# A second attention that is entered by a quarter batch, with its bf16 parts cut on TensorE and ScalarE

## The chip, the cores and the metric

One core of a Trainium2 chip. The metric is the time of one execution on the device, in microseconds (us), lower is better; the median of several runs is given. The engines are TensorE (PE), VectorE (DVE), ScalarE (ACT), GpSimd (POOL) and SyncE (SP), which only issues DMAs here. Each works through its own instructions in order and waits on semaphores.

## The reference, cut to what matters

Two layers work on x of shape (4, 512, 128) in float32. Layer 0: modulated layer norm, linear attention with rotary embedding, a top-1 mixture of 8 experts. Layer 1: modulated layer norm, differential attention, a top-2 mixture of 8 experts. The change touches how layer 1's attention is entered:

```python
h = _layernorm(x, axis=-1) * (1 + ca) + sa          # per batch row b
qkv = x @ Wqkv                                      # (4, 512, 384)
q = qkv[..., :2 * Hx].reshape(Bx, 2 * NQ, Sx, HD)   # a plain reshape, no transpose
k = qkv[..., 2 * Hx:2 * Hx + G].reshape(Bx, NKV, Sx, HD)
scores = jnp.einsum('bhqd,bhkd->bhqk', q, k) / math.sqrt(HD)   # causal, softmax
```

Since q and k are reshaped without a transpose, one of the 8 key heads of a batch row consists of 64 consecutive tokens. So 128 tokens, one tile, hold everything that two groups of heads need.

## The kernel before, in words

The kernel has two phases, `phase_first` (layer 0) and `phase_last` (layer 1). x stays on chip as 16 tiles of 128 tokens by 128 features, four to a batch row, with token 4p + i in partition p of tile i. Layer 0's experts leave their rows in DRAM (`back_rows`). Phase two begins when they are written (near 129 us).

**Entry of the second attention.** POOL issues 16 indirect DMAs (`rows_back`, line 1555), one a tile. DVE scales each row by its gate, adds it to x and takes the statistics (`first_rows` for batch 0, `scaled_rows`, `added`, `spread` for the others). POOL raises variances to the power -1/2 (`Norm.deviations`, line 111). ACT normalises (`Norm.normalise`, line 123; for batch 0 DVE makes two of the four tiles, line 1682), PE transposes (line 1949), and ACT applies scale and bias and writes the features with a stride of four, which puts the tokens in order (`rows_t`, line 1836). PE then makes queries (two products of 512 tokens, line 1961), keys (1968) and values (1977). All is done by whole batch rows.

**Three bf16 parts.** Queries and keys are cut into three bf16 parts whose sum is the float32 value, so that one bf16 product over 72 rows stands for a float32 one. The high part is a cast by ACT from the bank (`highest`, 1846), DVE makes the remainder (`remainders`, 1637), ACT casts it (`middle`, 1860), and POOL subtracts for the low part (`lowest`, 1502; for batch 0 DVE, 1690). SP writes the parts to DRAM in an order that turns features into heads (`write_part`, 1353 to 1367) and loads them back as 72 rows for two groups at a time (`stage`, 1375: three copies of the queries, keys part by part). `stage(0)` waits for all ten DMAs of batch 0.

**The loop.** There are 32 groups, one per key head and batch row. For a group, PE makes 9 granules of scores (`max_scores`, 1981), from which DVE takes the row maxima (`maximum`, 1709), POOL splits these (`split_maxima`), and SP carries them to where they are rows of the next product. PE then makes the scores with the maxima subtracted (`scores`, 2000), ACT the exponentials (1867), POOL the causal masks (1534), PE the product with the values (2021). Maxima run three groups ahead. The maxima of groups 0 and 1 come before the loop; in step 0 PE and DVE do those of groups 2 and 3; from then on one group a step. The order on every engine is written out by hand: PE's from line 2037, DVE's from 1750, ACT's from 1888, POOL's from 1563, SP's from 1449. `warming` are products whose result nobody reads.

## Time and profile before

| | |
|---|---|
| median of 3 runs | 587.73 us (586.12 to 588.39) |
| span of the profiled execution | 586.0 us; the page gives no other time of it |
| PE busy | 526.7 us, 90% |
| DVE busy | 424.8 us, 72% |
| ACT busy | 328.6 us, 56% |
| POOL busy | 315.5 us, 54% |

The span runs from the first to the last instruction of the profiled execution; the runs' times have what lies around it as well. Where the span is cut into 40 slices, 14.65 us each, the entry lies in slices 9 to 14 (129 to 199 us), the loop from there to slice 28.

### The profile page before, as it was taken

What the parts mean: (1) busy time and instruction counts of PE and PEld (TensorE: products, weight loads), DVE (VectorE), ACT (ScalarE), POOL (GpSimd) and SP (SyncE); (2) the same over time, 40 slices, a digit from 0 to 9 for tenths busy, and PEclk for the clock granted to TensorE, in tenths of its full rate; (3) what the DMA queues carried; (4) which work ended last, traced back from release to release, by engine and by line L of the source; (5) the groups of instructions that cost most, each with busy time, mean ns of one, the idle gap of its engine ahead of it and who ended that gap; (6) DMA issues with size and microseconds to landing.
All of it is one profiled execution on the core that took longest, in us unless ns stands there. A gap on an engine that the chain in (4) does not pass through costs nothing.

```text
span 586.0 us, 13132 instructions
## 1 busy us (share of the span) xinstructions
PE 526.7 (90%) x4044; PEld 374.2 (64%) x4044; DVE 424.8 (72%) x1662; ACT 328.6 (56%) x544; POOL 315.5 (54%) x478
## 2 busy tenths in 40 slices
PE   5989979967489999999999999999998899999960
PEld 5667769965157445444444454445577799999960
DVE  4776736735859899999999999996678454454436
ACT  3854426632573477777777777776630544444423
POOL 3441154417644486566686668666710677777630
PEclk9999989998699899999999999999999899999995
DMA  8500112221671546647634653433850111111115
GB/s 317 221 2 19 55 35 71 71 70 52 126 145 24 122 104 129 126 108 169 153 88 110 154 135 72 93 91 66 299 151 19 45 48 51 49 49 51 43 37 204
DMA packets 90498, 58.21 MB, mean 99 GB/s; under 512 B 72674, under 2 KB 76771, under 8 KB 88615
## 3 DMA queue, kind: packets, MB, share of 16 engines
q1 hardware_dynamic: 81550, 41.18, 28.0%
q0 software_dynamic: 3744, 7.68, 5.1%
q10 hardware_dynamic: 5136, 8.52, 4.1%
q8 instruction: 35, 0.57, 0.4%
q14 instruction: 33, 0.26, 0.2%
HBM read 37.72 MB, written 19.63 MB: 98 GB/s over the span
## 4 chain that ended last, share of the span: by engine, by line
PE 76%; DVE 12%; DMA 4%; issue 3%; ACT 3%; POOL 2%; SPq 0%; ACTq 0%; POOLq 0%; DVEq 0%
PE banks L1167 15%; PE banks L2021 13%; PE banks L2009 12%; PE banks L1995 11%; PE banks L1180 9%; DVE banks L1718 2%; PE banks L1961 1%; PE banks L1154 1%; PE banks L765 1%; DMA f_hg<-scratch_h_rows,r_source 1%; PE banks L366 1%; DMA a_at<-scratch_back_rows,home 1%; PE banks L2109 1%; DVE f_upd L1080 1%; DVE a_rest_ L1637 1%
## 5 line engine op out<-in xcount | busy, mean ns | idle before, releaser
L1718 DVE CUSTOM_DVE_ANT_1 banks<-banks,a_mask 128x480 f32<-128x480 f32 (+14 forms) x480 | 190.0, 459 | 14.7 <-PE banks L1995 12.9
L1867 ACT ACTIVATE a_prob_<-banks 128x1024 f32<-128x1024 f32 x160 | 154.1, 1021 | 48.7 <-PE banks L2009 48.7
L1534 POOL TENSOR_SCALAR_AFFINE_SELECT a_prob_<-a_prob_ 128x512 f32<-128x512 f32 x128 | 80.8, 635 | 67.0 <-ACT a_prob_ L1867 67.0
L1995 PEld LDWEIGHTS banks<-a_k_u_,a_q_u_ 72*128 72x128 bf16 x512 | 64.9, 148 | 64.5 <-DVE a_neg_max_ L1718 31.1
L1995 PE MATMUL banks<-a_k_u_,a_q_u_ 72*128 72x512 bf16 (+15 forms) x512 | 102.4, 291 | 2.4 <-DVE a_neg_max_ L1718 2.4
L1167 PE MATMUL banks<-f_hgt,f_w_now 128*112 128x128 f32 (+1 forms) x808 | 101.2, 277 | 0.0
L2009 PE MATMUL banks<-a_q_u_,a_k_x_ 75*128 75x512 bf16 x320 | 97.4, 386 | 0.4 <-ACT a_prob_ L1867 0.4
L1167 PEld LDWEIGHTS banks<-f_hgt,f_w_now 128*112 128x112 f32 (+1 forms) x808 | 95.6, 184 | 0.0
L978 POOL DMA_INDIRECT f_hg<-scratch_h_rows,r_source x62 | 59.6, 962 | 61.2 <-DVE r_source L299 31.6
L2021 PE MATMUL banks<-a_prob_,a_v_g_ 128*32 128x512 f32 (+3 forms) x1024 | 83.5, 444 | 0.4 <-POOL a_prob_ L1534 0.4
L1718 DVE DVE_READ_ACCUMULATOR2_ANT a_neg_max_<- 128x1 f32 x512 | 72.3, 143 | 0.0
L1180 PE MATMUL banks<-w,f_hidt 112*128 (+1 forms) x496 | 66.2, 277 | 0.0
L1180 PEld LDWEIGHTS banks<-w,f_hidt 112*128 112x128 f32 (+1 forms) x496 | 60.9, 193 | 0.4 <-issue 0.4
L1111 ACT COPY f_w_now<-w 128x448 f32 (+1 forms) x62 | 31.3, 506 | 41.8 <-issue 22.4
L984 POOL DMA_INDIRECT scratch_back_rows<-f_y,r_home x39 | 38.4, 984 | 27.3 <-DVE f_y L1056 26.9
L1042 DVE TENSOR_TENSOR f_hidt<-banks,f_sil 112x512 f32<-112x512 f32 x39 | 27.0, 692 | 33.6 <-PE banks L1167 28.0
L2021 PEld LDWEIGHTS banks<-a_prob_,a_v_g_ 128*32 128x32 f32 x1024 | 27.1, 110 | 37.0 <-issue 19.7
L1030 DVE COPY f_w_now<-w 128x448 f32 (+1 forms) x62 | 25.9, 418 | 30.7 <-issue 29.7
L1095 ACT COPY f_hgt<-banks 128x128 f32<-128x128 f32 x62 | 16.4, 265 | 52.2 <-PE banks L1154 52.2
L2009 PEld LDWEIGHTS banks<-a_q_u_,a_k_x_ 75*128 75x128 bf16 x320 | 26.6, 102 | 17.0 <-ACT a_prob_ L1867 12.5
L1512 POOL TENSOR_SCALAR a_k_x_<-a_k_u_ 72x512 bf16<-72x512 bf16 x32 | 35.4, 1105 | 0.1
L1878 ACT COPY a_o_sb_<-banks 128x512 f32<-128x512 f32 x32 | 18.7, 585 | 18.7 <-PE banks L2021 18.7
(247 smaller groups left out, 714.1 us busy)
## 6 DMA issues: line engine op xcount, KB each, us to landing
a_q_u_<-scratch_q_parts SPq DMA_DIRECT2D x15, 576.0 KB
scratch_o_rows<-a_o_sb_ ACTq DMA_DIRECT2D x28, 256.0 KB, 2.2
w<-in_w SPq DMA_DIRECT2D x2, 2048.0 KB, 10.5
w<-in_w SPq DMA_DIRECT2D x2, 1792.0 KB, 12.3
scratch_q_parts<-a_part_ SPq DMA_DIRECT2D x24, 128.0 KB
a_k_u_<-scratch_k_parts SPq DMA_DIRECT2D x48, 48.0 KB
f_back<-scratch_back_rows SPq DMA_DIRECT2D x4, 512.0 KB, 4.7
w<-in_w SPq DMA_DIRECT2D x2, 896.0 KB, 19.6
```

The source lines that it names most:

```text
L978: nc.gpsimd.indirect_dma_start(out=hg[s % AHEAD][:], out_offset=None, in_=h_rows[:, :], in_offset=bass.IndirectOffsetOnAxis(ap=source[:, s ...
L984: nc.gpsimd.indirect_dma_start(out=back_rows[:, :], out_offset=bass.IndirectOffsetOnAxis(ap=home[:, s:s + 1], axis=0), in_=y[s % YR][:], i ...
L1111: nc.scalar.copy(w_now[s % 2][:, 0, :], w_first(e)).then_inc(w_a, 1)
L1167: last = nc.tensor.matmul(PS[0:FC, 4 + 2 * q + n, c * P:(c + 1) * P], w_now[q][:, n, c * FC:(c + 1) * FC], hgt[q][:], start=True, stop=True)
L1180: last = nc.tensor.matmul(PS[:, 2 + q, 0:D], hidt[q][0:FC, c, :], w_down[0:FC, bass.ds(e, 1), c, :].rearrange("p a d -> p (a d)"), start=( ...
L1512: nc.gpsimd.tensor_scalar(k_x[g % RING][0:ROWS, :].rearrange("r (t c) -> r t c", c=CK), k_u[r][:, :, g % 2 * TG:(g % 2 + 1) * TG].rearrang ...
L1534: nc.gpsimd.affine_select(out=block_p, in_=block_p, pattern=[[0, JH], [1, P]], compare_op=ALU.is_ge, fill=0.0, base=0, channel_multiplier= ...
L1718: last = nc.vector.tensor_tensor_reduce(out=found, in0=found, in1=mask[:, :, TG - 4 * (t + 1):], scale=-1.0, scalar=-MASKED, op0=ALU.add, ...
L1867: nc.scalar.activation(prob[g % 2][:, 2 * e:2 * e + 2].rearrange("p s j t c -> p (s j) t c"), PS[:, b0:b0 + 2, :].rearrange("p s (j c t) - ...
L1995: last = nc.tensor.matmul(PS[:, a % 3, off:off + width], queries[:, g % 2, :, t], k_u[r][:, :, g % 2 * TG:g % 2 * TG + 4 * (t + 1)], start ...
L2009: last = nc.tensor.matmul(PS[:, 3 + 2 * ((NE * g + e) % 2) + n, :], k_x[g % RING][0:ROWS + PARTS, kb * P:(kb + 1) * P], queries[:, g % 2, ...
L2021: last = nc.tensor.matmul(PS[32 * j:32 * (j + 1), 7, kb * P:].rearrange("p (q f) -> p q f", f=P), v_g[g % VR][:, kb, :], prob[g % 2][:, FI ...
```

## The change

- **Tokens.** Layer 0 now has token 128i + p in partition p of tile i. x is loaded so, layer 0's rows go to DRAM so, and the rotary tables and token numbers follow. Layer 1 still wants token 4p + i at its end, so x goes to DRAM and back in loop groups 12 to 16 (`x_rows`). `rows_t` needs no stride.
- **Pieces.** Rows are normalised in five pieces, `ROW_PIECES`: tile 0; tiles 1 to 3; then batches 1, 2, 3. Products and cuts go by tiles: tile 0, tiles 1 to 3, then pairs (`CUT_PIECES`). DVE normalises batch 0, ACT batch 1, POOL batches 2 and 3. The first unit's parts have DRAM of their own, and its load waits for nine small DMAs alone.
- **Cuts.** Products of a tile go into one bank, 384 columns of queries and keys and 64 of values, and that group is not closed. ACT casts the 384 columns; PE multiplies the cast part by minus the identity into the same bank (`lessened`); ACT casts again; and once more. `remainders`, `lowest` and `middle` go.
- **Order.** On PE the maxima of groups 0 and 1 stand between the products, transposes and subtractions of batches 1 to 3. Warming products among the maxima of group 1 go; four are added before batch 1's transpose. On DVE the row work of batches 2 and 3 stands among the maxima of group 0.

PE's new order after the start, one item each; M(g,a) is `max_scores`, P(u) `products`, L(n,w) `lessened`, T(n) `transposed`: T(0) P(0) L(0,0) L(0,1) T(1) P(1..3) L(1,0) L(1,1) four warming products T(2) M(0,0) M(0,1) P(4..7) M(0,2) L(2,0) L(3,0) M(0,3) L(2,1) T(3) M(0,4) L(3,1) P(8) P(9) M(0,5) P(10) P(11) M(0,6) L(4,0) L(5,0) M(0,7) L(4,1) T(4) M(0,8) M(1,0) L(5,1) P(12) P(13) M(1,1) P(14) P(15) M(1,2) L(6,0) M(1,3) L(7,0) M(1,4) L(6,1) M(1,5) L(7,1) M(1,6..8), then the loop.

The diff, cut to its core (comments name the engine; lines that only go can be seen in the functions above):

```diff
-    tok = np.stack([cos.reshape(P, NI, HD), crossed.reshape(P, NI, HD)], axis=1)
+    tok = np.stack([t.reshape(NI, P, HD).transpose(1, 0, 2) for t in (cos, crossed)], axis=1)
...
-                ac.dma_start(x_sb[:, b * NI:(b + 1) * NI, :], dram["x"][b].rearrange("(p i) d -> p i d", i=NI)).then_inc(x_in[b], 16)
+                ac.dma_start(x_sb[:, b * NI:(b + 1) * NI, :], dram["x"][b].rearrange("(i p) d -> p i d", i=NI)).then_inc(x_in[b], 16)
...
+ROW_PIECES = ((0, 1), (1, 4), (4, 8), (8, 12), (12, 16))
+CUT_PIECES = ((0, 1), (1, 4)) + tuple((u, u + 2) for u in range(4, UNITS, 2))
...
+        piece_ready = ((rows_dve, 1), (rows_dve, 2), (rows_act, 1), (rows_pool, 1), (rows_pool, 2))
...
+                if u == 0:
+                    sp.dma_start(k_u[0][:].rearrange("r c t -> r (c t)"),
+                                 dram["k_parts_first"].rearrange("d a c t -> (d a) (c t)").unsqueeze(0)
+                                 .to_broadcast([PARTS, HD * PARTS, CK * 2 * TG])).then_inc(stage_in[0], 16 * PARTS)
...
             for n in range(PARTS):
-                write_part(0, n)
+                write_part(0, n, slice(0, 1), first_out)
             stage(0)
+            for n in range(PARTS):
+                write_part(0, n, slice(1, PER_B), parts_out[0])
+            write_values(0)
             stage(1)
             values(0)
-            for n in range(PARTS):
-                write_part(1, n)
             maxima_out(0)
             maxima_in(0)
+            for n in range(PARTS):
+                write_batch(1, n)
             maxima_out(1)
             stage(2)
...
+                if 0 <= g - 4 * PARTS - 1 < B:
+                    rows_in(g - 4 * PARTS - 1)
+                if 0 <= g - 4 * PARTS < B:
+                    rows_out(g - 4 * PARTS)
...
+            def normalised(n):                                    # POOL
+                gp.wait_ge(norm.line_ready, n - 1)
+                for t in range(*ROW_PIECES[n]):
+                    last = nc.gpsimd.tensor_scalar(xn[:, t, :], x_sb[:, t, :], norm.rstd[:, t:t + 1], norm.line[:, t:t + 1],
+                                                   ALU.mult, ALU.add)
+                last.then_inc(piece_ready[n][0], 1)
...
-            rows_back(0, range(NI))
-            rows_back(1, range(2))
+            rows_back(0, range(3))
             norm.deviations(gp, 0)
-            rows_back(1, range(2, NI))
-            rows_back(2, range(NI))
+            rows_back(0, range(3, NI))
+            rows_back(1, range(1))
             norm.deviations(gp, 1)
+            rows_back(1, range(1, NI))
+            rows_back(2, range(1))
+            norm.deviations(gp, 2)
+            rows_back(2, range(1, NI))
             rows_back(3, range(NI))
-            gp.wait_ge(norm.rstd_ready, 2)
+            gp.wait_ge(norm.rstd_ready, 3)
             for r in range(RING):
                 nc.gpsimd.memset(k_x[r][64:96, :], 1.0).then_inc(fills, 1)
             gp.wait_ge(fills, RING)
-            norm.deviations(gp, 2)
             norm.deviations(gp, 3)
-            gp.wait_ge(norm.rstd_ready, B)
+            gp.wait_ge(norm.rstd_ready, 4)
+            normalised(3)
+            norm.deviations(gp, 4)
+            cut_out(0)
+            gp.wait_ge(norm.rstd_ready, 5)
+            normalised(4)
...
+            norm.lines(ve, 2)                                     # DVE
+            for a in range(2):
+                maximum(0, a)
             scaled_rows(2)
             added(2)
-            lowest_first()
             spread(2)
+            for a in range(2, 4):
+                maximum(0, a)
+            norm.lines(ve, 3)
             scaled_rows(3)
...
+            def third(n, which):                                  # ACT
+                first_unit, end = CUT_PIECES[n]
+                b, i, count = first_unit // NI, first_unit % NI, end - first_unit
+                made, done = ((cut_mm, hi_ready), (rest_mm, mid_ready), (low_mm, lo_ready))[which]
+                ac.wait_ge(made, n + 1)
+                nc.scalar.copy(part[b][:, which, :, i * P:(i + count) * P].rearrange("f s (u t) -> f u s t", t=P),
+                               PS[:, 3 + i:3 + i + count, 0:3 * P].rearrange("f u (s t) -> f u s t", s=3)).then_inc(done, 1)
...
+            for b in range(1, B):
+                early, late_pair = 2 * b, 2 * b + 1
+                third(early, 0)
+                third(late_pair, 0)
+                values_out(b)
+                third(early, 1)
+                third(late_pair, 1)
+                third(early, 2)
+                if b + 1 < B:
+                    rows_t(b + 2)
+                third(late_pair, 2)
...
+            def products(u):                                      # PE
+                b, i = u // NI, u % NI
+                bank, tokens = 3 + i, h_t[b % 2][:, i * P:(i + 1) * P]
+                pe.wait_ge(ht_ready, b + 2 if u else 1)
+                if b >= 1:
+                    pe.wait_ge(lo_ready, 1 + min(n for n, (_, end) in enumerate(CUT_PIECES) if end > u - NI))
+                    pe.wait_ge(v_ready, b)
+                for n in range(3):
+                    nc.tensor.matmul(PS[:, bank, n * P:(n + 1) * P], wqk[:, n * D:(n + 1) * D], tokens,
+                                     start=(n == 0), stop=False, skip_group_check=True)
+                last = nc.tensor.matmul(PS[:, bank, 3 * P:3 * P + D // 2], tokens, wv, start=False, stop=True, skip_group_check=True)
+                if u + 1 in (end for _, end in CUT_PIECES):
+                    last.then_inc(cut_mm, 1)
+
+            def lessened(n, which):
+                first_unit, end = CUT_PIECES[n]
+                pe.wait_ge((hi_ready, mid_ready)[which], n + 1)
+                if n and not which:
+                    pe.wait_ge(v_ready, first_unit // NI + 1)
+                for u in range(first_unit, end):
+                    b, i = u // NI, u % NI
+                    last = nc.tensor.matmul(PS[:, 3 + i, 0:3 * P].rearrange("p (s t) -> p s t", s=3), sb["minus_ident"],
+                                            part[b][:, which, :, i * P:(i + 1) * P], start=False, stop=True, skip_group_check=True)
+                last.then_inc((rest_mm, low_mm)[which], 1)
```

## Rows read from the trace of the kernel before

**Rows 1.** Chain of waits, in order of time: start us, us, what.
```profile
140.56 2.52 DMA a_at<-scratch_back_rows,home
143.10 1.15 DVE a_o_b_ L1645 x4
...
192.31 0.07 DVE a_neg_max_ L1718
...
463.86 1.75 PE banks L1167 x16
```

**Rows 2.** Stretches: start:end, length, busy by engine, granted TensorE clock, DMA share, GB/s.
```profile
156.00:158.00 2.00, 2.00 (x3) 0.79 (x3) 1.63 (x6) 0.38 (x1) 0.51 (x1) 0.50 0.45 81
166.00:184.00 18.00, 15.10 (x79) 9.48 (x77) 14.58 (x55) 9.33 (x13) 9.43 (x10) 1.00 0.47 77
228.96:236.03 7.07, 7.07 (x63) 3.49 (x66) 6.66 (x34) 5.38 (x8) 4.41 (x9) 1.00 0.55 102
```

**Rows 3.** Timeline of DVE: start us, us, engine line op out<-in xcount.
```profile
180.18 1.81 DVE L1637 TENSOR_TENSOR a_rest_<-banks,a_part_ 128x1024 f32<-128x1024 f32 x2
185.82 0.77 DVE L1718 CUSTOM_DVE_ANT_0 banks<-banks,a_mask 128x512 f32<-128x512 f32 x1
```

**Rows 4.** Timeline of PE; in brackets idle before and who ended it.
```profile
133.19 6.51 PE L2035 MATMUL banks<-a_wqk,ident 128*128 128x256 f32 x20 [5.88 <-DMA a_at<-scratch_back_rows,home]
140.21 0.66 PE L1949 MATMUL banks<-ident,a_xn 128*128 128x128 f32 x4 [0.20 <-ACT a_xn L1892]
...
153.16 1.11 PE L1949 MATMUL banks<-ident,a_xn 128*128 128x128 f32 x4 [6.87 <-ACT a_xn L125]
...
168.14 1.10 PE L1977 MATMUL banks<-a_wqk,a_h_t_ 128*128 128x64 f32 x8
...
177.38 0.37 PE L1995 MATMUL banks<-a_k_u_,a_q_u_ 72*128 72x480 bf16 x1
...
198.56 2.79 PE L2021 MATMUL banks<-a_prob_,a_v_g_ 128*32 128x384 f32 x24
...
207.21 1.50 PE L2021 MATMUL banks<-a_prob_,a_v_g_ 128*32 128x384 f32 x24
...
210.98 1.07 PE L2021 MATMUL banks<-a_prob_,a_v_g_ 128*32 128x512 f32 x8 [0.41 <-POOL a_prob_ L1534]
...
214.76 1.50 PE L2021 MATMUL banks<-a_prob_,a_v_g_ 128*32 128x384 f32 x24
```

**Rows 5.** Timeline of ACT, first attention's copy-out, second's normalisation and highest parts.
```profile
12.35 0.76 ACT L663 ACTIVATE h_t<-banks,mod_t 128x512 f32<-128x512 f32 x1
...
157.62 1.65 ACT L125 ACTIVATE a_xn<-x_sb,a_line,a_rstd 128x128 f32<-128x128 f32 x4 [2.06 <-DVE a_line L119]
159.44 1.01 ACT L1846 CAST a_part_<-banks 128x1024 bf16<-128x1024 f32 x1 [0.17 <-PE banks L1961]
161.28 0.58 ACT L1846 CAST a_part_<-banks 64x512 bf16<-64x512 f32 x1 [0.83 <-PE banks L1968]
```

**Rows 6.** Timeline of SP, its issues of DMAs.
```profile
154.75 0.59 SPq L1366 DMA_DIRECT2D scratch_k_parts<-a_part_  x1
157.32 0.83 SPq L1371 DMA_DIRECT2D a_q_u_<-scratch_q_parts  x1
```

**Rows 7.** The page's DMA queues: packets, MB, share of 16 engines.
```profile
q0 software_dynamic: 3744, 7.68, 5.1%
q10 hardware_dynamic: 5136, 8.52, 4.1%
```

**Rows 8.** Timeline of POOL.
```profile
146.64 1.05 POOL L114 TENSOR_TENSOR a_rstd<-a_veps,minus_half 128x4 f32<-128x4 f32 x1
192.72 0.22 POOL L1524 TENSOR_TENSOR a_max_rest<-a_neg_max_,a_max_p_ 128x16 f32<-128x16 f32 x1
207.06 3.27 POOL L1502 TENSOR_TENSOR a_part_<-a_rest_,a_part_ 128x1024 bf16<-128x1024 f32 x2
```

**Rows 9.** Instructions of line 1540: duration ns min/median/max, first and last start.
```profile
L1540 POOL TENSOR_SCALAR a_r_b<-a_r_b,a_coef_p x3: 603/610/612, 271.2 to 384.3; 128x128 f32<-128x128 f32 x3
```

More of the change, by code:

```diff
@@ L88, with __init__ @@
 class Norm:
-    def __init__(self, nc, sb, name, xn, buf, semaphore):
+    def __init__(self, nc, sb, name, xn, buf, semaphore, pieces=tuple((b * NI, (b + 1) * NI) for b in range(B))):
+        self.pieces = pieces
         self.nc, self.x, self.xn, self.minus_half = nc, sb["x"], xn, sb["minus_half"]
@@ L276, in one_hots @@
             last = nc.vector.tensor_tensor(self.rows[:, k], self.in_tile[:, k],
[L277 removed]
+                                           self.sb["tokens"][:, self.layer].unsqueeze(2).to_broadcast([P, NT, S]), ALU.mult)
             if k + 1 < K:
@@ L1213 @@
 PER_B = KVH // 2
+ROW_PIECES = ((0, 1), (1, 4), (4, 8), (8, 12), (12, 16))
+CUT_PIECES = ((0, 1), (1, 4)) + tuple((u, u + 2) for u in range(4, UNITS, 2))
+LAST_CUT = tuple(max(n for n, (_, end) in enumerate(CUT_PIECES) if end <= PER_B * (b + 1)) for b in range(B))
 RING = 4
@@ L1283, in phase_last @@
         wv = wqk[:, 2 * D + D // 2:]
-        part = [part_of[q] for q in (0, 1, 0, 2)]
-        bank_of = (3, 0, 3, 3)
         def second(name, shape):
@@ L1627, in _ @@
             ch = Chain(ve, dve)
-            def remainders(b):
-                q = b % 2
-                if b == 2:
-                    ve.wait_ge(lo0_ready, 2)
-                if b == 3:
-                    ve.wait_ge(lo_ready, 2)
-                for n, (rows, at_) in enumerate(areas):
-                    ve.wait_ge(hi_ready, 2 * b + n + 1)
-                    nc.vector.tensor_tensor(rest[q][0:rows, at_], PS[0:rows, bank_of[b] + at_.start:bank_of[b] + at_.stop, :],
-                                            part[b][0:rows, 0, at_], ALU.subtract).then_inc(rest_ready, 1)
             def scaled_rows(b):
@@ L1856, in middle, with rows_t @@
-            def middle(b):
-                q = b % 2
-                for n, (rows, at_) in enumerate(areas):
-                    ac.wait_ge(rest_ready, 2 * b + n + 1)
-                    nc.scalar.copy(part[b][0:rows, 1, at_], rest[q][0:rows, at_]).then_inc(mid_ready, 1)
+            def rows_t(n):
+                first_row, end = ROW_PIECES[n]
+                q, tokens = first_row // NI % 2, slice(first_row % NI * P, (end - 1) % NI * P + P)
+                b = first_row // NI
+                ac.wait_ge(ht_mm, n + 1)
+                if b >= 2:
+                    ac.wait_ge(cut_mm, LAST_CUT[b - 2] + 1)
+                nc.scalar.activation(h_t[q][:, tokens], PS[:, 7, tokens], ACT.Identity, scale=mod_t[:, 1, 0, 1, b:b + 1],
+                                     bias=mod_t[:, 1, 0, 0, b:b + 1]).then_inc(ht_ready, 1)
@@ L1965, in key_products, with transposed @@
[L1965 to L1979 removed]
+            def transposed(n):
+                first_row, end = ROW_PIECES[n]
+                pe.wait_ge(*piece_ready[n])
+                if n >= 1:
+                    pe.wait_ge(ht_ready, n)
+                for t in range(first_row, end):
+                    last = nc.tensor.transpose(PS[:, 7, t % NI * P:(t % NI + 1) * P], xn[:, t, :], ident[:])
+                last.then_inc(ht_mm, 1)
@@ L2214, in build @@
         sb["table"] = keep("table", [P, TABLE])
-        squares = keep("squares", [P, 2, P], BF16)
+        squares = keep("squares", [P, 3, P], BF16)
         sb["squares"] = squares
-        for n, name in enumerate(("below", "ones")):
+        for n, name in enumerate(("below", "ones", "minus_ident")):
             sb[name] = squares[:, n, :]
         sb["router"] = keep("router", [P, 2, E])
-        sb["tokens"] = keep("tokens", [P, NT])
+        sb["tokens"] = keep("tokens", [P, 2, NT])
         sb["home0"] = keep("home0", [P, NT], I32)
@@ L2265, in layouts @@
     above = np.triu(np.ones((P, P)), 1)
-    out["tokens"] = 1.0 + np.arange(B * T, dtype=np.float32).reshape(B, P, NI).transpose(1, 0, 2).reshape(P, NT)
+    rows = 1.0 + np.arange(B * T, dtype=np.float32)
+    out["tokens"] = np.stack([rows.reshape(B, NI, P).transpose(2, 0, 1).reshape(P, NT),
+                              rows.reshape(B, P, NI).transpose(1, 0, 2).reshape(P, NT)], axis=1)
     spare = 2 * B * T + np.arange(most_tiles(2) * P, dtype=np.float32).reshape(-1, P).T
@@ L2275, in layouts @@
     out["amask"] = amask.astype(np.float32)
-    out["squares"] = np.stack([above, np.ones((P, P))], axis=1).astype(np.float32)
+    out["squares"] = np.stack([above, np.ones((P, P)), -np.eye(P)], axis=1).astype(np.float32)
     out["router"] = np.stack([a["L0_ffn_w_router"], a["L1_ffn_gate_w"].T], axis=1)
```

361 lines of the change are left out of this document (169 added, 192 removed).

## The prediction

> **What bounds the kernel now.** The page first: TensorE (PE) is busy in most of the span, which is no answer for a change at one place. So I followed the chain of waits from the end of the first expert layer into the second attention [rows 1]. It has four links. The expert rows come back by indirect DMAs that POOL issues; batch 0 is normalised, multiplied and split; batches 1 to 3 pass through PE; then the maxima on VectorE (DVE) set the pace. The table of stretches shows the end of it: in the loop PE does one group in 7.07 us and is busy for all of it [rows 2].
>
> So the question is when the loop gets into its stride. My mark is the first granule of group 2's maxima on DVE, at 185.82 us [rows 3]. From there DVE needs two groups of 6.4 us (185.82 to the last maximum of group 2 at 192.31 [rows 1, 3]) before PE can set the pace, with the change and without it, since the order of work there stays. What moves the mark moves the end one for one. Everything below is a schedule for it, in us of the span, against the profiled execution (span 586.0; the page has no other time of that execution; the median of the three runs, 587.73, is 1.7 above the span).
>
> **Batch 0, the first quarter.** POOL's first gather and DVE's first row stay. PE however does ten warming products first, 133.19 to 139.70 [rows 4], and they are kept, ahead of the first transpose. That began at 140.21 [rows 4]; it can begin at about 139.9. A quarter batch gains nothing up to here. Then, for 128 tokens:
> - one transpose with its drain, 0.2 (four took 0.66 cold [rows 4]); copies on ScalarE (ACT): 1024 columns took 1.01 and 512 took 0.58 [rows 5], so 0.84 ns a column and 0.15 fixed: 0.26 for 128 columns, 0.47 for a third of 384;
> - products: three of 128 columns at 0.22 (16 records, eight products, in 1.75 [rows 1]) and one that loads the tokens as weights, 0.26 (four in 1.10 [rows 4]): 0.92 in all;
> - each subtraction on PE: a bf16 product of 480 columns standing alone takes 0.37 [rows 4]; no row shows one that adds into a filled bank. Bounds 0.2 and 0.6, I take 0.37.
>
> 139.9 + 0.2 + 0.26 + 0.92 = 141.3; with three thirds and two subtractions (2.2, handovers in it) the high third is there at 141.8, the low one at 143.6. SyncE (SP) then issues nine small DMAs. Its row for a keys' part is 0.59 [rows 6]; issue need not shrink with size, so 0.65 with the gap, 5.9 for nine: 141.9 to 147.8. In the trace 1.98 passed from the end of the last part's issue, 155.34, to the load that waits for its landing, 157.32 [rows 6]: 149.8. Queries 0.83 [rows 6] and keys 0.7: 151.3. With the 2.5 that a gather took to land [rows 1] the first unit is in at 153.8. Bounds 152.5 and 156.
>
> How many engines carry the new key load, no row here separates. The Trainium skill (DMA: Bandwidth & Descriptors, Rules for kernel authors) says that a leading broadcast of c copies confines a DMA to at most c of the 16 engines; this load has a leading broadcast of three. By the rule each engine would move 24 pieces of 2 KB, 1.8 us at 75 ns a packet (ACT's queue q10: 4.1% of 16 x 586 us over 5136 packets [rows 7]), and the landing would be near 155.4; the sum would stay, since 2.2 us of cover follow.
>
> **The rows of batches 1 to 3.** POOL's queue is in order and spaces its gathers by 1.25. Now three powers stand between the gathers instead of two, each waits for DVE's statistics, and each holds the gathers behind it. A power over four columns takes 1.05, a subtraction over 16 columns 0.22 [rows 8], so a power is paid by the column: 0.43 for one, 0.83 for three (bounds 0.22 and 1.05). Then:
> - power 0 waits for row 0's statistics (134.5). Row 3 is gathered at 135.2 (133.8 before) and lands at 137.7; DVE needs 1.5 for it; power 1 ends at 140.1;
> - batch 1's other rows are gathered from 140.3, land at 145.3; DVE scales, adds and takes statistics, 3.47 as in the chain from 143.10 on [rows 1], to 148.8; power 2 ends at 149.9. Before, this batch's ended at 147.69 [rows 8];
> - seven gathers, 150.1 to 158.9; memsets 1.9; power 3 to 161.9; then POOL itself normalises batch 2 in four operations of 0.61 [rows 9], less overlap: 162.1 to 164.45. ACT had this batch done at 159.27 [rows 5].
>
> Meanwhile PE and ACT have batch 0's other three tiles split at 152.1, ACT normalises batch 1 (1.65 [rows 5]), and the first maxima go out at 154.3, 12 us sooner. That is the change's visible success, and I expect nearly all of it to be given back. Products of tiles 4 to 7 start at 155.1 and take 3.7; this chain reaches the transpose of batch 2 at 162.2, where PE stands until 164.45. Queued behind it on PE are maxima (0,4) and all later ones, and DVE waits for those. This wait is the 2.2 of cover for everything before it.
>
> **Batches 2 and 3, the ring.** Transposes 0.44, copy-out 0.76, contiguous like the first attention's [rows 5]: products at 165.75. One batch is then a ring through PE and ACT: four tiles 3.68, a maximum between them 0.25, the late pair's high third 0.80 (768 columns), values 0.36, a subtraction 0.4, early and late middle thirds and the early low one 2.40, next copy-out 0.76, handovers 0.3: 8.95. Products of batch 3 at 174.7. There 3.68 + 0.25 + 0.80 + 0.36 + 0.1 gives 179.9; subtraction, maximum, subtraction, maximum (1,4): 181.2. DVE starts on that at 181.5 and has four granule steps of 0.77 and the last of 0.94 left, out of the 6.4 of a group: 185.5. ACT's last thirds end at 183.5, so scores (0,0) are not late.
>
> DVE no longer makes remainders in there (3.6, two pairs of 1.81 [rows 3]). That buys nothing: DVE is waiting. The row work of batches 2 and 3, 3.4 each, now lies among the maxima and fits the same waits; if the ring were short, it would be DVE's bound.
>
> **The sum.** The mark: 185.5 against 185.82, -0.3. POOL's low parts of batch 3 took 3.27 in front of a mask [rows 8]; PE waited 0.41 for it, and that step took 7.55 (207.21 to 214.76) instead of 7.07 [rows 2, 4]; they are gone: -0.5. The start: x arrives in 512-byte pieces. The indirect queue, all rows of that size, took 5.1% for 7.68 MB, ACT's queue 4.1% for 8.52 MB [rows 7], so 1.05 MB costs 1.1 us more of all 16 engines while they are full; 0 to 1.1, I take 0.2, since batch 0's load goes first. The layer-0 rows out in such pieces are hidden by the router's DVE work. x out and back is eight DMAs of 256 KB in groups 12 to 16, under a loop without a PE gap, and SP's waits there are for things long done: 0, at most 0.5. Total -0.6: span 585.4, median 587.1.
>
> **Rivals.**
> *A, the clock (slower).* PE's granted clock was 0.50, the 1.2 GHz level, at 156 to 158, after PE had stood idle for 6.87; in 166 to 184 it was 1.00, the 2.4 GHz level [rows 2, 4]. It can fall without such a gap: the 24 records at 198.56 took 2.79, the same at 207.21 took 1.50 [rows 4]. The new ring leaves PE some 3 us of work in the 5.2 before batch 3's products, where warming products stood. At the lower level these products cost 3.7 more and transposes, subtractions and maxima 0.9: 591.7. It decides once batch 3's products run under a clock below 0.9. Against it: 166 to 184 held 1.00 with 15.1 of 18 busy. 17%. The Trainium skill (TensorE: Matmul & The Clock Gate, A second HAM failure mode) says that short idle moments between groups of products that cycle through banks can make the clock swing; by this rule A is the case, 591.7.
> *B, the late drop goes.* 198.56 to 207.21 is 8.65 for a step of 7.07 [rows 2, 4]. I leave it in, since the step before it is unchanged. If it doesn't recur: -1.6, 585.5. 20%.
> *C, a shorter ring (faster).* If DVE were the bound from 154.6, two groups (12.8), two batches' rows (6.8) and the lines would end at 174.5. The rows forbid that, but if weight loads hide under products, and gathers and powers run closer, 3 to 6 us go: 582.5. 18%.
> *D, the first unit is late.* A landing beyond 156.5, by slow issue or few engines, eats the cover and adds up to 2: 589. 5%.
> The forecast itself: 40%, own range 586 to 589.
>
> **Numbers.** 0.5% is 2.9 us, about what a measurement tells from no change. Faster, under 584.8: C and a quarter of B, 0.22. Slower, over 590.7: most of A and the tails of the others, 0.18. Same: 0.60. Range 582 (C) to 592 (A).
>
> **What would show it.** Right: the first maxima near 154.5; a PE wait for POOL's normalised rows from about 162 to 164.5; the products of batches 2 and 3 9 us apart; group 2's first maximum near 185.5; no 0.4 wait in the step of group 1's masks; DVE waits for PE, a dozen us in sum, inside groups 0 and 1. Wrong: batch 2's rows ready before 162 or batches under 7.5 apart (C), a clock of 0.5 in 165 to 183 (A).

## The result, and the profile after

The changed kernel takes 590.17 us (median; 589.84 to 590.94), the kernel before beside it 587.28. The ratio is 1.0056, 95% interval 1.0037 to 1.0075: slower by 0.56%. The profiled execution has a span of 587.9 against 586.0, TensorE busy 528.2 us of it. The forecast was 587.1, a little faster than before. The measured time moved the other way: it lies inside the range (582 to 592), but outside the forecast's own bounds (586 to 589). Some executions of a kernel run several microseconds longer than its others at a lower granted clock; the ratios leave them out, and the profiled executions of e4_ring (598.02 us) and e5_dve (595.19 us) below are of this kind.

The mark, the first granule of group 2's maxima on DVE, went from 185.82 [rows 3] to 188.75. Timelines of DVE, POOL and PE of the kernel after (start us, us, engine, line, operation, out<-in, count; in brackets the idle time before it and what ended it):

```profile
156.59 0.70 DVE L1758 CUSTOM_DVE_ANT_0 banks<-banks,a_mask 128x512 f32<-128x512 f32 x1 [5.90 <-PE banks L2031]
...
158.79 1.14 DVE L1697 SCALAR_TENSOR_TENSOR a_o_b_<-a_at,gate,gates 128x128 f32<-128x128 f32 x4 [0.82 <-DMA a_at<-scratch_back_rows,home]
...
162.01 0.17 DVE L117 TENSOR_SCALAR a_veps<-a_mv 128x4 f32<-128x4 f32 x1
162.09 0.62 DVE L1758 CUSTOM_DVE_ANT_1 banks<-banks,a_mask 128x448 f32<-128x448 f32 x1
...
162.63 0.63 DVE L1758 CUSTOM_DVE_ANT_1 banks<-banks,a_mask 128x416 f32<-128x416 f32 x1
...
163.40 0.16 DVE L129 SCALAR_TENSOR_TENSOR a_line<-a_mv,a_rstd 128x4 f32<-128x4 f32 x1
...
188.75 0.77 DVE L1758 CUSTOM_DVE_ANT_0 banks<-banks,a_mask 128x512 f32<-128x512 f32 x1
```

```profile
149.46 1.03 POOL L123 TENSOR_TENSOR a_rstd<-a_veps,minus_half 128x4 f32<-128x4 f32 x1 [4.19 <-DVE a_veps L117]
...
153.27 0.96 POOL L1620 DMA_INDIRECT a_at<-scratch_back_rows,home  x1 [0.30 <-issue]
...
159.30 1.91 POOL L1638 MEMSET a_k_x_<- 32x512 bf16 x4
162.33 1.03 POOL L123 TENSOR_TENSOR a_rstd<-a_veps,minus_half 128x4 f32<-128x4 f32 x1 [1.12 <-DVE a_veps L117]
163.77 2.44 POOL L1562 TENSOR_SCALAR a_xn<-x_sb,a_rstd,a_line 128x128 f32<-128x128 f32 x4 [0.40 <-DVE a_line L129]
```

```profile
151.86 2.95 PE L2065 MATMUL banks<-a_wqk,ident 128*128 128x256 f32 x8
154.82 0.66 PE L1987 MATMUL banks<-ident,a_xn 128*128 128x128 f32 x4
156.11 0.64 PE L2031 MATMUL banks<-a_k_u_,a_q_u_ 72*128 72x512 bf16 x2 [0.64 <-DMA a_k_u_<-scratch_k_parts_first]
...
162.18 0.34 PE L2031 MATMUL banks<-a_k_u_,a_q_u_ 72*128 72x416 bf16 x1
162.90 0.50 PE L2013 MATMUL banks<-a_part_,squares 128*128 128x384 bf16 x2 [0.39 <-ACT a_part_ L1895]
166.27 1.11 PE L1987 MATMUL banks<-ident,a_xn 128*128 128x128 f32 x4 [2.86 <-POOL a_xn L1562]
...
168.25 1.65 PE L1999 MATMUL banks<-a_h_t_,a_wqk 128*128 128x128 f32 x6
...
178.28 0.94 PE L1999 MATMUL banks<-a_h_t_,a_wqk 128*128 128x128 f32 x6
```

Read from the top, these rows are one chain. DVE stood for 5.90 us for the first maxima, made two of them, and only then began the rows of batch 2, at 158.79. Two things had to end before those rows: the maxima, at 158.0, and the landing of batch 2's last gather, at 158.8, 5.5 us after its issue at 153.27. POOL's power, batch 2's line (the shift that the normalisation adds) and its normalisation follow; that line also stands behind maxima (0,2) and (0,3) on DVE. PE waits 2.86 us for all this and transposes batch 2 at 166.27, where the forecast had 164.45.

The wait has a second price. The table of stretches of the kernel after, behind it (columns as in [rows 2]; the last three are the granted clock, the DMA share and GB/s):

```profile
164.00:166.00 2.00, 0.00 (x0) 0.00 (x0) 1.93 (x7) 0.25 (x1) 2.00 (x4) 0.56 0.69 205
166.00:168.00 2.00, 1.73 (x8) 1.28 (x8) 1.07 (x8) 0.58 (x1) 1.15 (x2) 0.50 0.63 162
168.00:170.00 2.00, 2.00 (x10) 1.75 (x9) 0.72 (x4) 1.00 (x2) 1.12 (x2) 0.50 0.02 6
170.00:172.00 2.00, 2.00 (x15) 1.99 (x15) 0.17 (x1) 0.39 (x1) 0.00 (x0) 0.74 0.00 0
```

PE came back at the 1.2 GHz level and stayed there for some 5 us, where before 166 to 184 held 1.00 [rows 2].

Behind the mark the forecast's picture holds. Of PE in the kernel after, the answer to the 24 records in [rows 4]:

```profile
201.49 2.56 PE L2057 MATMUL banks<-a_prob_,a_v_g_ 128*32 128x384 f32 x24
210.14 1.50 PE L2057 MATMUL banks<-a_prob_,a_v_g_ 128*32 128x384 f32 x24
217.20 1.50 PE L2057 MATMUL banks<-a_prob_,a_v_g_ 128*32 128x384 f32 x24
```

The slow step recurs (8.65 as before) and the step of 7.55 is 7.06: POOL's low parts are gone from in front of the mask, -0.49. The mark's +2.93 less this is +2.44, and POOL's first gather of layer 1's expert rows starts 2.43 later (455.65 against 453.22). POOL before, and after:

```profile
453.22 1.11 POOL L978 DMA_INDIRECT f_hg<-scratch_h_rows,r_source  x1 [18.96 <-DVE r_source L299]
```

```profile
455.65 1.11 POOL L989 DMA_INDIRECT f_hg<-scratch_h_rows,r_source  x1 [18.95 <-DVE r_source L309]
```

The span ends up +1.9: the last 0.5 comes back in the last expert phase, whose first products ran at the higher clock (1.75 for 16 records, where before the first two groups took 2.90 and 2.17).

### The profile page after: what moved, and what is told of

Its sections match the earlier page's. It is cut to its first block, busy times and chain, and to the rows that moved or that the text cites. A ratio compares the mean times of both kernels' runs of the same rounds, so it can differ in the third digit from the quotient of the medians.

```text
span 587.9 us, 13328 instructions
## 1 busy us (share of the span) xinstructions
PE 528.2 (90%) x4128; PEld 381.0 (65%) x4128; DVE 416.3 (71%) x1654; ACT 328.6 (56%) x543; POOL 310.8 (53%) x481
## 4 chain that ended last, share of the span: by engine, by line
PE 75%; DVE 11%; DMA 5%; POOL 3%; ACT 2%; issue 2%; SPq 0%; POOLq 0%; DVEq 0%; ACTq 0%
PE banks L1178 15%; PE banks L2057 13%; PE banks L2045 12%; PE banks L2031 11%; PE banks L1191 9%; DMA a_at<-scratch_back_rows,home 2%; DVE banks L1758 2%; PE banks L1165 1%; PE banks L1999 1%; PE banks L776 1%; PE banks L376 1%; DMA f_hg<-scratch_h_rows,r_source 1%; PE banks L2166 1%; DVE f_upd L1091 1%; PE banks L826 1%
## 5 line engine op out<-in xcount | busy, mean ns | idle before, releaser
L1178 PE MATMUL banks<-f_hgt,f_w_now 128*112 128x128 f32 (+1 forms) x808 | 99.7, 275 | 0.0
L1178 PEld LDWEIGHTS banks<-f_hgt,f_w_now 128*112 128x112 f32 (+1 forms) x808 | 94.0, 182 | 0.0
```

The lines of the kernel that those rows point to most:

```text
L1178: last = nc.tensor.matmul(PS[0:FC, 4 + 2 * q + n, c * P:(c + 1) * P], w_now[q][:, n, c * FC:(c + 1) * FC], hgt[q][:], start=True, stop=True)
```

## The experiments

Two numbers carry them: when PE begins the transposes of batch 2, T(3), and the mark. A time of a whole execution also holds the accidents of TensorE's clock further on. The entry itself does not begin at the same time in every profiled execution: POOL's first gather of the phase (start in the table; 130.04 in the kernel before) lies between 128.13 and 130.48. And PE's products of tiles 1 to 3, around 142 to 150, ran either at the upper clock level (0.89 us a tile) or at the lower (1.59 to 1.65). Marks are therefore best compared from the start, and between executions with the same tiles.

| kernel | start | tiles 1 to 3 | T(3) | PE's wait for POOL | mark | mark - T(3) | mark - start | median us | ratio to before, 95% |
|---|---|---|---|---|---|---|---|---|---|
| after | 129.83 | upper | 166.27 | 2.86 | 188.75 | 22.48 | 58.92 | 590.17 | 1.0056 (1.0037 to 1.0075) |
| e11_again | 128.13 | lower | 166.56 | 2.53 | 189.61 | 23.05 | 61.48 | 590.91 | 1.0061 (1.0047 to 1.0074) |
| e1_hold | 130.23 | upper | 167.03 | 2.53 | 189.36 | 22.33 | 59.13 | 591.05 | 1.0081 (1.0055 to 1.0107) |
| e2_warm | 128.97 | lower | 167.37 | filled | 188.07 | 20.70 | 59.10 | 589.55 | 1.0068 (1.0037 to 1.0098) |
| e6_keys | 129.08 | lower | 167.38 | 2.53 | 190.16 | 22.78 | 61.08 | 590.31 | 1.0053 (1.0036 to 1.0070) |
| e3_rows | 130.48 | upper | 163.98 | none | 184.90 | 20.92 | 54.42 | 584.38 | 0.9965 (0.9951 to 0.9978) |
| e5_dve | 129.60 | lower | 165.25 | none | 186.17 | 20.92 | 56.57 | 589.34 | 1.0028 (1.0002 to 1.0053) |
| e9_both | 130.16 | upper | 163.59 | none | 184.51 | 20.92 | 54.35 | 584.64 | 0.9946 (0.9928 to 0.9964) |
| e10_nowarm | 129.72 | upper | 165.33 | none | 186.25 | 20.92 | 56.53 | 588.98 | 1.0024 (1.0010 to 1.0038) |
| e8_all | 130.02 | upper | 161.52 | none | 183.22 | 21.70 | 53.20 | 590.05 | 1.0036 (1.0007 to 1.0064) |

(e4_ring's median is 589.03, ratio 1.0013, 0.9996 to 1.0029; the marks of its profiled execution are left out. The mark of e5_dve is best compared with those of e6_keys and e11_again, whose tiles 1 to 3 also ran at the lower level.)

### e11_again: what repeats

No edit.

> The changed kernel itself, unaltered, once more, to see what of its profile repeats. By the theory of the late rows the mark is 188 to 190 again, TensorE waits 2.3 to 3 us for POOL's normalised rows of batch 2 and its granted clock is 0.50 behind that wait, in every execution; the drop of the clock some 12 us behind the mark is there in some executions and not in others, and then the median is 589 to 591. If the mark came at 186 or sooner in this execution, the loss would be an accident of the first profile.

Timelines of DVE, POOL and PE of this second execution of the changed kernel:

```profile
157.74 1.13 DVE L1697 SCALAR_TENSOR_TENSOR a_o_b_<-a_at,gate,gates 128x128 f32<-128x128 f32 x4
...
163.19 0.60 DVE L1758 CUSTOM_DVE_ANT_1 banks<-banks,a_mask 128x416 f32<-128x416 f32 x1 [1.36 <-PE banks L2031]
163.70 0.14 DVE L1758 DVE_READ_ACCUMULATOR2_ANT a_neg_max_<- 128x1 f32 x1
163.70 0.16 DVE L129 SCALAR_TENSOR_TENSOR a_line<-a_mv,a_rstd 128x4 f32<-128x4 f32 x1
```

```profile
161.28 1.03 POOL L123 TENSOR_TENSOR a_rstd<-a_veps,minus_half 128x4 f32<-128x4 f32 x1 [1.95 <-DVE a_veps L117]
164.08 2.43 POOL L1562 TENSOR_SCALAR a_xn<-x_sb,a_rstd,a_line 128x128 f32<-128x128 f32 x4 [1.76 <-DVE a_line L129]
```

```profile
162.81 0.34 PE L2031 MATMUL banks<-a_k_u_,a_q_u_ 72*128 72x416 bf16 x1
163.54 0.50 PE L2013 MATMUL banks<-a_part_,squares 128*128 128x384 bf16 x2 [0.39 <-ACT a_part_ L1895]
166.56 1.12 PE L1987 MATMUL banks<-ident,a_xn 128*128 128x128 f32 x4 [2.53 <-POOL a_xn L1562]
```

The wait, its size and the late mark repeat. What differs tells most: DVE's rows began at 157.74 with no wait for a DMA, and the power was done at 162.3, yet POOL stood 1.76 for the line, which DVE issues behind maximum (0,3). So two of DVE's places in its order hold the rows, and the slow landing of the gather (153.27 to 158.79) was only on top in the first execution, by 0.82. The second of these places closes a ring through PE itself: PE makes the scores of granule (0,3), DVE takes their maximum and only then makes the line, POOL normalises, and PE transposes. From granule (0,3) on PE to T(3) it takes 3.75 here (162.81 to 166.56), and 3.75 or 3.76 in e1, e2 and e6 as well; in the first execution 4.09. That is the wait of 2.53 of e11, e1 and e6, at three different times.

### e1_hold: are the DMA queues the cause?

```diff
             stage(0)
+            sp.wait_ge(back_in[2], 16 * NI)
             for n in range(PARTS):
                 write_part(0, n, slice(1, PER_B), parts_out[0])
```

> SyncE holds batch 0's remaining q parts and later writes until the last expert rows of batch 2 are in; nothing else changes. Landing theory: the last gather of batch 2 (issued at 153.27 in the changed kernel, landed 5.5 us later) was slow because these writes and the first unit's loads filled the DMA engines. Then it now lands about 2.6 after its issue (near 156), POOL's normalised rows end near 164.4 instead of 166.2, and the mark (group 2's first maximum on VectorE) comes near 186.5 instead of 188.75, with the median near 588. Rival, POOL's order: the gathers of batch 2 and the powers stand in a queue behind VectorE's statistics, so the landing is not what counts; then the normalised rows still end within 0.5 us of 166.2, and the mark and the median (590.2) stay. If the held parts are missed by the second unit, the mark gets later than 188.75.

T(3) came at 167.03 behind a wait of 2.53. From 150 to 163 the hardware queue's packets took 39.6% of the engines' time instead of 58.0%, DVE did not wait for the gather, and nothing was gained. DMA writes are not what sets T(3). In this execution the first keys were in only at 157.2, so that the first two maxima, and behind them DVE's rows (158.92), were no earlier than in the changed kernel: DVE's order holds them without any late landing.

### e3_rows and e5_dve: the order

e3 has both hunks below, e5 of DVE only the move of batch 2's rows and of its line.

```diff
-            rows_back(2, range(1))
+            rows_back(2, range(NI))
             norm.deviations(gp, 2)
-            rows_back(2, range(1, NI))
             rows_back(3, range(NI))
-            gp.wait_ge(norm.rstd_ready, 3)
-            for r in range(RING):
-                nc.gpsimd.memset(k_x[r][64:96, :], 1.0).then_inc(fills, 1)
-            gp.wait_ge(fills, RING)
             norm.deviations(gp, 3)
             gp.wait_ge(norm.rstd_ready, 4)
             normalised(3)
+            gp.wait_ge(*piece_ready[3])
+            for r in range(RING):
+                nc.gpsimd.memset(k_x[r][64:96, :], 1.0).then_inc(fills, 1)
+            gp.wait_ge(fills, RING)
...
             norm.lines(ve, 2)
-            for a in range(2):
-                maximum(0, a)
             scaled_rows(2)
             added(2)
             spread(2)
-            for a in range(2, 4):
+            for a in range(2):
                 maximum(0, a)
             norm.lines(ve, 3)
+            for a in range(2, 4):
+                maximum(0, a)
```

> POOL issues all of batch 2's gathers at once, ahead of its subtractions and power, and the memsets go behind the normalised rows; VectorE makes batch 2's rows ahead of the first two maxima. Nothing of PE's or ScalarE's order changes. Order theory: the wait of TensorE at batch 2's transposes for POOL's normalised rows goes, they start near 163.4 or sooner at clock 1.00, and the mark comes 3 to 4.5 us sooner (184.3 to 185.8), the median 585.5 to 587. Rival, the DMA landing: gathers issued at once land no sooner, since the engines are full at 154 to 162 us, the rows end within 1 us of 166.2 and the mark moves by less than 1.5. Rival, the ring: even with the rows there early TensorE comes to batch 2's transposes no sooner than 164, and the gain ends at 3.

> Only VectorE's order changes: batch 2's rows (scaling, sum, statistics, 3.5 us) and its line stand ahead of the first two maxima instead of behind them; POOL keeps its order of gathers, power and memsets. In the changed kernel VectorE waited 5.9 us for the first maxima (to 156.59), made two, and began the rows at 158.79. VectorE's-queue theory: the rows begin when the last gather is in (about 156 to 158.5), POOL's normalised rows end at 163.5 to 165 instead of 166.2, the clock in 166 to 171 is 1.00 if TensorE's wait falls under about 1.5 us, and the mark comes 1.5 to 3.9 us sooner (184.9 to 187.2). Rival, POOL's order and the landing of the gathers alone: the last gather of batch 2 lands at 158.8 whatever VectorE does, the rows end within 0.4 of 166.2, and the mark stays near 188.7.

Timelines of POOL and PE of the kernel with both:

```profile
158.79 1.74 POOL L1562 TENSOR_SCALAR a_xn<-x_sb,a_rstd,a_line 128x128 f32<-128x128 f32 x4 [1.63 <-DVE a_line L129]
```

```profile
163.98 0.60 PE L1986 MATMUL banks<-ident,a_xn 128*128 128x128 f32 x4
...
165.72 0.94 PE L1998 MATMUL banks<-a_h_t_,a_wqk 128*128 128x128 f32 x6 [0.59 <-ACT a_h_t_ L1885]
...
174.42 0.94 PE L1998 MATMUL banks<-a_h_t_,a_wqk 128*128 128x128 f32 x6
```

The rows are there 5.7 us sooner (160.5 against 166.2), PE has no wait, the clock holds 1.00 from 166 on, and the mark comes 3.85 sooner (4.5 counted from the start). The median falls to 584.38, 1 us under what I expected; in the profiled execution the late drop behind the mark did not recur (its step took 7.07). That is below the kernel before: with this order the same change is 0.35% faster. DVE's order alone brings the mark forward too:

```profile
158.22 1.14 DVE L1697 SCALAR_TENSOR_TENSOR a_o_b_<-a_at,gate,gates 128x128 f32<-128x128 f32 x4 [7.96 <-DMA a_at<-scratch_back_rows,home]
...
161.52 0.69 DVE L1758 CUSTOM_DVE_ANT_0 banks<-banks,a_mask 128x512 f32<-128x512 f32 x1
```

```profile
163.21 1.76 POOL L1562 TENSOR_SCALAR a_xn<-x_sb,a_rstd,a_line 128x128 f32<-128x128 f32 x4 [0.41 <-DVE a_line L129]
```

```profile
165.25 0.60 PE L1987 MATMUL banks<-ident,a_xn 128*128 128x128 f32 x4
```

These are DVE, POOL and PE of the kernel with DVE's order alone. Its first maximum is five microseconds later than in the changed kernel (161.52 against 156.59), and its mark 2.6 earlier. The first maxima, which the change brings forward so far, are worth nothing by themselves. The gather landed at 158.2 with DVE waiting: here the landing is the gate, as the landing theory said, once the order no longer hides it. Its T(3) is 1.3 later than in e3 because tiles 1 to 3 ran at the lower level in this execution. Against e6 and e11, where they did so too, its mark is 4.5 to 4.9 sooner from the start; e3 gains the same 4.5 to 4.7 on after and e1, where they ran at the upper level.

One caution: the rows end at 165.0 here, and PE comes for them at 165.25, late itself. With tiles 1 to 3 at the upper level it would have come some 2 us sooner by e3 (T(3) 33.5 behind the start there, 35.7 here) and have waited; so that DVE's order alone removes the wait is shown for late tiles only. POOL's order alone was not run. The bound of 1.5 us that I had named for the wait is a guess that no run tests. The median of 589.34 does not show the gain: the executions spread from 585.75 to 595.19.

### e2_warm: the price of the cold stretch

```diff
+            warming(7, 6, 256)
             transposed(3)
             max_scores(0, 4)
```

> Six warming products of 256 columns are put ahead of batch 2's transposes on TensorE, where it stood idle for 2.86 us and came back at a granted clock of 0.50 for 166 to 171 us. Clock theory: the clock then reads 1.00 from 166 on, products of batch 2 take 0.89 a tile instead of 1.39 to 1.65, and the mark comes 1.5 to 2 us sooner (near 187), the median near 588.5. Rival, latency: the ring between TensorE and ScalarE is bound by its hand-overs, so a warm clock moves the mark by less than 0.7 us and the median stays at 590.

The rows were even later here (167.3), and T(3) with them, but the clock was 1.00 from 164 on. From T(3) to the mark it took 20.70, where the four executions with the cold stretch (the lower clock level behind the wait) took 22.33 to 23.05 and those without a wait, with PE's order unchanged, 20.92. So the cold stretch costs 1.4 to 2.1 us, and the clock theory holds. The mark is only 0.7 sooner than in the first execution, but tiles 1 to 3 ran at the lower level here; against e11 and e6, where they did too, it is 2.0 to 2.4 sooner from the start. The warming products do nothing for the rows.

### e6_keys: the first unit's keys

```diff
-                    sp.dma_start(k_u[0][:].rearrange("r c t -> r (c t)"),
-                                 dram["k_parts_first"].rearrange("d a c t -> (d a) (c t)").unsqueeze(0)
-                                 .to_broadcast([PARTS, HD * PARTS, CK * 2 * TG])).then_inc(stage_in[0], 16 * PARTS)
+                    for a in range(PARTS):
+                        sp.dma_start(k_u[0][a * PARTS * HD:(a + 1) * PARTS * HD].rearrange("r c t -> r (c t)"),
+                                     dram["k_parts_first"].rearrange("d a c t -> (d a) (c t)")).then_inc(stage_in[0], 16)
```

> Only the first unit's keys change: three DMAs of 48 KB into 24 partitions each instead of one DMA whose source is repeated by a leading broadcast of three. In the changed kernel the single load was issued by 150.75 and the first maximum waited for it to 156.1, 5.3 us. Few-engines theory: split up they land about 2.6 after their last issue (at some 152.2), so near 155, and everything behind the first maxima is 1 us sooner: the mark near 187.7. Load theory: the 5.3 us are the full queues of 150 to 156 (gathers, both query loads of 288 KB, batch 0's writes); then the two more issues of 0.7 make the landing later, 156.5 to 157, and the mark no earlier than 188.75.

Not answered by the mark: in this execution PE itself came to the first maxima only at 156.9 (tiles 1 to 3 ran at the lower level). The three issues took 1.35 together, less than the 2.1 I expected. SP and PE of e8, which has the split keys too:

```profile
150.79 1.35 SPq L1440 DMA_DIRECT2D a_k_u_<-scratch_k_parts_first  x3
```

```profile
155.73 0.64 PE L2035 MATMUL banks<-a_k_u_,a_q_u_ 72*128 72x512 bf16 x2
```

PE did not wait there: three loads are in within 3.6 us of their last issue. One load with a leading broadcast took 5.4 (150.75 to 156.11) in the changed kernel, 5.9 in e1 with the writes held, 4.7 in e3. The records of the DMA pieces in the traces answer it without PE. The keys are 72 pieces of 2 KB, and the first begins 1.7 to 2.0 us after the issue began in each of the seven executions below. The pieces of the single load are then spread over 3.3 to 3.6 us (after, e11, e1, e3), those of the three loads over 1.7 to 2.3 (e6, e9, e8). On average 2.2 to 2.7 pieces were under way at once in the single load, and 3.4 to 4.7 in the three.

That speaks for few engines, and holding the writes did not help. The rule that the prediction weighed (the Trainium skill, DMA: Bandwidth & Descriptors, Rules for kernel authors: a leading broadcast of c copies keeps a DMA to at most c engines) agrees with this spread, though no record names a piece's engine. The prediction's estimate by that rule was a landing near 155.4, at 0.075 us a piece; the pieces took 0.11 to 0.13 each, and PE had its keys at 156.1.

### e4_ring and e8_all: the ring drawn together

e4 is e3 with the values copied piece by piece behind each high third, the late pair's middle third behind the next copy-out, and on PE the first subtraction of each piece and the next transposes earlier; e8 adds to it DVE's rows of batch 3 ahead of the second pair of maxima and the split keys. The core:

```diff
                 third(early, 0)
-                third(late_pair, 0)
-                values_out(b)
+                values_out(early)
                 third(early, 1)
-                third(late_pair, 1)
+                third(late_pair, 0)
+                values_out(late_pair)
                 third(early, 2)
                 if b + 1 < B:
                     rows_t(b + 2)
+                third(late_pair, 1)
                 third(late_pair, 2)
```

> As the kernel with the rows of batch 2 early, and beside it the ring between TensorE and ScalarE is drawn together: ScalarE copies the values piece by piece right behind the high third of the same piece, and TensorE does each piece's first subtraction as soon as a product group lies between, instead of both pieces' values standing ahead of it. Ring theory: one batch goes from 9.8 us (first products of batch 2 at 168.45, of batch 3 at 178.28 in the changed kernel) to about 7, and the mark comes near 180 to 183, the median 582 to 585, below both kernels. Rival, VectorE: its row work and maxima of groups 0 and 1 are the bound once the rows are early; then the mark is no earlier than in the kernel with early rows alone.

> The kernel with the drawn-together ring, with batch 3's rows made by VectorE between the first and the second pair of maxima (in the ring kernel before it TensorE waited 2.56 us at batch 3's transposes for POOL's normalised rows, and the clock fell to 0.50 behind that wait), and with the first keys in three DMAs. Ring theory: no wait at batch 3's transposes, they start at 170 to 171 instead of 172.83 in the kernel with early rows alone, the mark comes at 182 to 183.5, the median at 581.5 to 583.5. Rival, clock: the shorter groups leave TensorE short idle moments, its clock falls in 160 to 200 anyway, and the median is 586 or more, with executions far apart. Rival, ScalarE: its thirds bound the ring at 8.7 us a batch in either order, and the mark is within 0.7 of 184.9.

e4 missed: PE waited 2.56 at batch 3's transposes, again for POOL's normalised rows and again with a clock of 0.50 behind it. A shorter ring needs the next batch's rows sooner. With them (e8), products of batches 2 and 3 are 7.83 apart (164.59 to 172.42) instead of 8.70, and the mark is at 183.22, the earliest of all and inside what the ring theory expected. But the median is 590.05, with executions from 584.44 to 592.64: the rival named the clock, and the record sides with it. The four executions of 591.65 and more have a mean granted clock of 0.952, the three of 585.04 and less 0.969. The profiled one took 585.04, so at which place the others lose their 6 us is not shown.

### e9_both and e10_nowarm: what is left

e9 is e3 with batch 3's rows earlier and the split keys; e10 is e9 without the four warming products ahead of T(2).

```diff
-            warming(1, 4, 256)
             transposed(2)
```

> The kernel with early rows of batch 2, TensorE's and ScalarE's order untouched, with batch 3's rows ahead of the second pair of maxima as well and the first keys in three DMAs. If the serial ring between TensorE and ScalarE is the bound once the rows are early, batch 3's rows buy nothing: the first products of batch 3 stay 8.7 behind those of batch 2, the mark is 184.9 less what the keys' load gives (0 to 1 us), the median 583.4 to 584.6. If VectorE's rows of batch 3 were the bound, the mark would be near 183 or sooner and the median below 583.

> The kernel with early rows of batches 2 and 3 and split first keys, less the four warming products that stand ahead of batch 1's transposes on TensorE (8 records, 2.91 us at a granted clock of 0.50, 152.35 to 155.3). Theory that they gate the entry: batch 1's transposes start at 152.4, the first maxima at 153 to 154.5 when the keys are in (2.6 to 3.5 after their last issue), and the mark comes 1 to 3 us sooner than 184.5. Rival, the clock: without them the products of batch 1 run at 0.50 (1.6 a tile instead of 0.89, 2.8 us for four), which eats the gain: mark within 0.7 of 184.5. Rival, rows: POOL's normalised rows of batch 2 (to 159.6) become the gate at batch 2's transposes, with a TensorE wait of about 1 us and a mark near 183.5.

e9's mark moved by 0.4 only (0.3 of it is the earlier start), as the serial ring says: its products of batches 2 and 3 are 8.70 apart as in e3. Its ratio, 0.9946, is the lowest, but its interval overlaps e3's and its median (584.64) is no lower, so a gain over e3 is not shown. e10 shows that the warming products gate nothing: T(2) comes 15.15 behind the first transpose with them (e9, 140.16 to 155.31) and without (139.55 to 154.70). PE and ACT there:

```profile
154.70 1.11 PE L1986 MATMUL banks<-ident,a_xn 128*128 128x128 f32 x4 [2.75 <-ACT a_xn L1940]
...
156.68 1.65 PE L1998 MATMUL banks<-a_h_t_,a_wqk 128*128 128x128 f32 x6
```

```profile
153.00 1.65 ACT L1940 ACTIVATE a_xn<-x_sb,a_line,a_rstd 128x128 f32<-128x128 f32 x4
```

T(2) waits for ACT's normalisation of batch 1, which stands behind batch 0's last third, and batch 1's first products then run at the lower level; the mark is 1.7 later, 2.2 from the start. So the products that I took for a delay are free cover.

## Why the prediction failed

- **The frame was right.** The mark moved the end one for one, the -0.5 of `lowest` came (-0.49), and no cost of x in small pieces shows at the mark: the chain into the second attention started as early as before (PE's warming at 132.87, before 133.19 [rows 4]), though this start differs by up to 2.3 us between executions of the versions.
- **The entry.** "Power 1 ends at 140.1" was 140.2; nine small writes ended at 147.95, forecast 147.8. "The first unit landed 153.8" was 156.1. The failed term is the landing, taken from a gather (2.5 [rows 1]) where this one load took 5.4. A faster load would still not have given "the first maxima at 154.3": batch 0's last cast ended at 153.2 where the forecast had 152.1, so ACT's normalisation of batch 1 ended at 154.8, and T(2) stands ahead of the maxima.
- **The cover that was none: the step that failed.** The prediction said "This wait is the 2.2 of cover for everything before it". A cover works only if what ends the wait does not itself hang on what is late. POOL's rows of batch 2 did: their scaling and statistics stand on DVE behind maxima (0,0) and (0,1), and their line behind (0,2) and (0,3). I wrote that this work "fits the same waits" and followed POOL's queue alone: memsets to 160.8, power 3 to 161.9. In the trace the power ended at 163.4 and the rows at 166.2, 1.8 late. The landing of batch 2's last gather is missing from that step too: it took 5.5 us, and ended 0.8 behind DVE's first two maxima. The 1.82 at T(3) is PE's own late arrival (163.4 against 162.2, behind the late keys) plus a wait of 2.86 instead of 2.25. Of that wait 2.53 moves with PE, since the ring through maximum (0,3) is 3.75 long in four other executions: so when PE arrived 1.2 later, the end of the wait came later too. e3 and e5 take DVE's places away, and the wait goes with them (in e5 with the caution above).
- **The clock behind that wait.** Rival A priced a fall of the clock, but for batch 3's products. The forecast already held a PE wait of 2.25 at T(3) and put no price on it. Measured: 1.4 to 2.1 (22.3 to 23.1 from T(3) to the mark, against 20.9 at the upper level). So rival A's mechanism decided at a place one batch ahead of the one that I named.
- **The ring was sized well.** The forecast had 21.05 from T(3) to the mark (164.45 to 185.5); four kernels without the wait measure 20.92. In the changed kernel the late T(3) and 1.43 more from there (22.48 against 21.05), the cold stretch, are the whole miss at the mark: 185.5 + 1.82 + 1.43 = 188.75.
- **Rival B** (the late drop doesn't recur) was wrong for the profiled execution and right as a doubt: the drop is there in after, e1, e2, e5, e8 and e10 (1.0 to 1.6 us, in e5 5.7), and not in e3, e6, e9 and e11. Rival C needed more than an order of rows: e8 reached a 7.8 us ring, and its median gave nothing back. Rival D named the right event (a late first unit), but I let it decide only beyond 156.5.

Sum: 585.4 forecast for the span, +3.25 at the mark, -0.7 in the rest, mostly the last expert phase: 587.9.

What stays open: what makes the clock fall some 12 us behind the mark in one execution and not in the next, and at which place e8's executions near 591 run at the lower clock; what POOL's order does alone; and whether DVE's order alone is enough when tiles 1 to 3 run at the upper level.

## What to carry to other kernels

Before a wait is counted as cover, follow what ends it back through every engine's order, and if the same late event stands in it, the cover is zero. Where an engine in order serves both an early result and the rows of the next stage, try the rows first: with DVE's order alone the first maxima came five microseconds later and the mark 2.6 sooner. A wait of TensorE of 2.5 to 2.9 us cost here another 1.4 to 2.1 in the clock behind it, so a forecast wait needs both prices.

## What the runs showed that I had not expected

- TensorE's clock around 142 to 149 had two states in one and the same program: tiles 1 to 3 took 0.89 each in the first execution of the changed kernel and 1.59 to 1.65 in e11, with the same work ahead of them.
- POOL's four normalising operations took 2.43 or 2.44 while DVE scaled and summed rows beside them (DVE's scaling then took 1.25 instead of 1.14), and 1.74 to 1.76 in e3 and e5, where DVE made maxima from the banks or stood.
- The drop behind the mark can be far larger than 1.6 us. PE in e5:

```profile
199.75 2.79 PE L2057 MATMUL banks<-a_prob_,a_v_g_ 128*32 128x384 f32 x24
212.53 2.54 PE L2057 MATMUL banks<-a_prob_,a_v_g_ 128*32 128x384 f32 x24
220.62 1.50 PE L2057 MATMUL banks<-a_prob_,a_v_g_ 128*32 128x384 f32 x24
```

One step of 7.06 us took 12.78 there, at a granted clock of 0.50, and the next one 8.09.
